# Weight chunks 8 to 19 loaded during the row stage, gathers issued five tiles ahead, row stores on ScalarE's queue

## The diff under test

Chunks 8 to 19 are loaded right behind chunks 0 to 7, four outstanding. The place of x's fp16 halves moves with `LOADED`, so it now overlaps the place of chunk 20. The load of `b2_all` goes ahead of the last confirmations. The four row stores are issued by ScalarE, on the queue that also carries the copy of x. Six gathers are issued before the first scatter, where there were four and a fifth right behind them, and later ones directly behind a scatter.

```diff
 AHEAD = 4
 POOL_SPLITS = 3
-LOADED = 2 * CPE
+LOADED = 5 * CPE
...
 RING = 6
-GATHERED = 4
...
-            for n in range(len(STORES)):
-                store_rows(n)
+            sp.dma_start(b2_all[:, :, :], b2.partition_broadcast(P)).then_inc(ld_b2, 16)
             for q in range(CPE):
                 confirm(q, LOADED // CPE)
...
             load_chunk(LOADED // CPE, 0)
             load_chunk(LOADED // CPE, 1)
-            sp.dma_start(b2_all[:, :, :], b2.partition_broadcast(P)).then_inc(ld_b2, 16)
...
-            for i in range(GATHERED):
+            for i in range(RING):
                 gather(i)
             pool.wait_ge(experts_known, 1)
             used = load_used(pool)
             for i in range(SLOT_TILES):
-                if_used(pool, used, i + GATHERED, lambda: gather(i + GATHERED))
                 if_used(pool, used, i, lambda: scatter(i))
+                if i >= 1:
+                    if_used(pool, used, i + RING - 1, lambda: gather(i + RING - 1))
...
+            def store_rows(n):
+
+                t, end = STORES[n]
+                act.wait_ge(rows_ready, end)
+                act.dma_start(both_rows[t * P:end * P, 0:D].rearrange("(t p) d -> p t d", p=P),
+                              xf[:, t:end, :]).then_inc(rows_stored[n], 16)
+
             for t in range(TT):
                 act.wait_ge(rows_ps, t + 1)
                 a.mul(xf[:, t, :], ps_rows[t % 4], 1.0 / WSCALE).then_inc(rows_ready, 1)
                 if t in HIGH_AFTER:
                     high(B + HIGH_AFTER.index(t))
+                for n, (_, end) in enumerate(STORES):
+                    if t + 1 == end:
+                        store_rows(n)
```

More of the change, by code:

```diff
@@ L333, in confirm @@
                 sp.sem_inc(landed, 1)
[L335 to L340, removed]
             for q in range(CPE):
```

## The computation

```python
def _L0_cond_ref(x, y, weight, mask, bias):      # x (2, 1024, 256), y (2, 8)
    masked_w = weight * mask[None, :, :]         # weight (8, 256, 256)
    w_bot = jnp.einsum('bg,got->bot', y, masked_w)
    return jnp.einsum('bnt,bot->bno', x, w_bot) + bias
def _L0_ffn_ref(x, gate_w, gate_b, w1, b1, w2, b2):   # 8 experts, H = 1024, D = 256
    xf = x.reshape(-1, d)
    top1 = jnp.argmax(xf @ gate_w.T + gate_b, axis=-1)
    out = jnp.zeros_like(xf)
    for e in range(n_experts):
        h = jax.nn.relu(xf @ w1[e].T + b1[e])
        y = h @ w2[e].T + b2[e]
        out = out + jnp.where((top1 == e)[:, None], y, 0)
    return out.reshape(b, s, d)
x = x + _L0_ffn_ref(_L0_cond_ref(...), ...)
```

## The kernel as it stood

| | before |
|---|---|
| median of the runs | 191.62 us |
| the profiled execution's own time | 191.46 us |
| span of its profile | 189.7 us |
| TensorE busy | 156.7 us (83%) |
| VectorE busy | 129.4 us (68%) |
| ScalarE busy | 107.4 us (57%) |
| GpSimd busy | 80.0 us (42%) |
| mean granted clock of TensorE | 0.933 |
| time of packets, SyncE's queue q1 | 36.6% of 16 engines' span |
| time of packets, ScalarE's queue q10 | 3.8% |
| time of packets, GpSimd's queue q0 | 10.4% |

### Profiler output for the unedited kernel

One profiled execution on the slowest core, in us unless ns is written; L12 is line 12 of the kernel. 1 busy time (PEld: TensorE's weight loads), 2 busy tenths in 40 slices (PEclk: granted clock), 3 DMA queues, 4 the chain that ended last, 5 costly groups with the idle time before them and its releaser, 6 DMA issues.

```text
span 189.7 us, 6163 instructions
## 1 busy us (share of the span) xinstructions
PE 156.7 (83%) x1768; PEld 133.8 (71%) x1769; DVE 129.4 (68%) x228; ACT 107.4 (57%) x188; POOL 80.0 (42%) x72
## 2 busy tenths in 40 slices
PE   0084998936968999999995998999999999999730
PEld 0023757823338999899994997999999998888620
DVE  0399498999469989999998976988562442562200
ACT  0610784781038797899886877887564346462100
POOL 2197499920770005542377353664424234222120
PEclk9998559997596999999999999999999999999995
DMA  4999989570379667687858776002222211001000
GB/s 99 360 415 408 408 276 341 190 253 1 105 224 401 241 235 238 233 248 218 260 206 259 271 241 214 25 32 87 74 57 86 61 64 54 31 21 41 3 31 1
DMA packets 13754, 33.26 MB, mean 175 GB/s; under 512 B 2588, under 2 KB 6812, under 8 KB 13601
## 3 DMA queue, kind: packets, MB, share of 16 engines
q1 hardware_dynamic: 8272, 24.39, 36.6%
q0 software_dynamic: 2688, 6.30, 10.4%
q10 hardware_dynamic: 2768, 2.26, 3.8%
HBM read 30.06 MB, written 6.95 MB: 195 GB/s over the span
## 4 chain that ended last, share of the span: by engine, by line
PE 42%; DMA 6%; issue 4%; POOL 2%; DVE 2%; DVEq 1%; ACT 1%; ACTq 1%; POOLq 0%
PE psum L925 21%; PE psum L909 19%; DMA rows_in<-both_rows,tok_of_slot 6%; POOL out L430 2%; PE psum L897 2%; DVE rows_in L743 1%; ACT wsp L505 1%; DVE hT L738 1%; DVE xs L730 0%; ACT hT L539 0%; DVEq L270 0%; ACTq L505 0%; DVEq L280 0%; ACTq L281 0%; DVE wsp L628 0%
## 5 line engine op out<-in xcount | busy, mean ns | idle before, releaser
L909 PE MATMUL psum<-xs,stage 128*128 128x128 f16 x1008 | 61.3, 222 | 2.3 <-DVE xs L730 2.2
L909 PEld LDWEIGHTS psum<-xs,stage 128*128 128x128 f16 x1008 | 59.3, 99 | 3.4 <-issue 2.9
L925 PE MATMUL psum<-wsp,hT 128*128 x504 | 58.5, 273 | 1.6 <-issue 1.3
L430 POOL DMA_INDIRECT out<-rows_in,tok_of_slot x21 | 24.5, 1167 | 76.1 <-DVE rows_in L743 73.2
L925 PEld LDWEIGHTS psum<-wsp,hT 128*128 128x128 f16 x504 | 47.4, 98 | 8.5 <-issue 2.6
L738 DVE SCALAR_TENSOR_TENSOR hT<-psum,hT 128x512 f16<-128x512 f32 x42 | 27.1, 684 | 13.3 <-ACT hT L539 13.2
L425 POOL DMA_INDIRECT rows_in<-both_rows,tok_of_slot x21 | 29.1, 1385 | 15.5 <-issue 14.7
L628 DVE SCALAR_TENSOR_TENSOR wsp<-wsp x25 | 29.6, 1222 | 5.1 <-ACT wsp L505 4.4
L524 ACT ACTIVATE psum<-b_col 128x1024 f32 x21 | 21.3, 1016 | 19.2 <-PE psum L886 11.9
L505 ACT ACTIVATE wsp<-wsp x25 | 25.1, 1049 | 3.7 <-issue 2.6
L539 ACT ACTIVATE hT<-psum 128x512 f16<-128x512 f32 x42 | 22.6, 583 | 5.0 <-PE psum L909 5.0
(11 more groups left out here) (109 smaller groups left out, 117.2 us busy)
## 6 DMA issues: line engine op xcount, KB each, us to landing
wsp<-w_all SPq DMA_DIRECT2D x32, 512.0 KB, 5.1
wsp<-cond_w SPq DMA_DIRECT2D x4, 512.0 KB, 7.1
wsp<-x_t SPq DMA_DIRECT2D x2, 1024.0 KB, 11.1
both_rows<-x_rows ACTq DMA_DIRECT2D x1, 2048.0 KB, 8.5
b_all<-b SPq DMA_DIRECT2D x1, 1024.0 KB, 9.2
both_rows<-stage SPq DMA_DIRECT2D x1, 768.0 KB, 3.7
both_rows<-stage SPq DMA_DIRECT2D x1, 640.0 KB, 3.3
both_rows<-stage SPq DMA_DIRECT2D x1, 384.0 KB, 2.9
```

What stands on the lines that cost most here:

```text
L430: g.indirect_dma_start(out, token(i), res[:, i % RING, :], None, bounds_check=TOK - 1, oob_is_err=False).then_inc(stored[i % RING], 16)
L909: last = t_.matmul(o, w1s[:, b, w:w + P], xs[:, b, xp, k * P:(k + 1) * P], start=False, stop=(c % 4 == 3 and k == KD - 1 and wp == 1), ski ...
L925: last = t_.matmul(ps_y[b], hT[:, b, hp, c * P:(c + 1) * P], w, start=False, stop=(c == KH - 1 and w is low), skip_group_check=True)
```

## A guess before measuring

From about 55 us on TensorE was taken to bound the kernel, its start set by the hand-over before it. 191.6 - 2.9 (waits for gathered rows) + 6 (late stores) = 194.7 us, range 189.0 to 200.0.

## On the chip

The edit cost 1.9% of the run time.

| | before | after |
|---|---|---|
| median of the runs | 191.62 us | 195.31 us |
| the profiled execution's own time | 191.46 us | 195.78 us |
| span of its profile | 189.7 us | 194.0 us |
| TensorE busy | 156.7 us | 156.8 us |
| mean granted clock of TensorE | 0.933 | 0.911 |

The changed kernel is slower: the ratio of the times is 1.0191, with a 95% interval of 1.0164 to 1.0217. TensorE does the same work in the same busy time; the difference is waiting.

The account below looks back on a forecast made before the run.

Parts of the forecast that it names:

- queues alternate by packet: DMA engines beside the early chunks: copy's 128 packets per engine take 23 us, ending near 49; stores near 55, gathers 8 us late.
- 131 ns: Forecast time of one weight packet on a DMA engine, 20 to 45 us before the change, against 49 ns for the copy's.
- The price of 6 us: Hand-over before the tiles: copy of x and row stores land late beside 6.3 MB of weights, so gathers start late; 6 us.
- the queues share by work: DMA engines beside the early chunks: pure sharing by work gives about half of the 8 us delay of the gathers.
- little of it hidden: Hand-over before the tiles: little of the 6 us taken for the late gathers is hidden.
- The credit of 2.9 us: Tiles from about 55 us on: gathers behind TensorE's three waits no longer share the engines with weights; 2.9 us won.
- the later stream of chunks: Weight chunks loaded beside the tiles: with twelve chunks in early, this stream ends near 85 us.
- The other side named in the forecast: Hand-over: idle engine time absorbs the early chunks, stores land before 46.8 us, leaving 188.7 us; faster by over 0.5%: 0.28.

## Looking back

### Why the prediction was right

**The main cause.** The twelve weight chunks were moved into the time in which the copy of x and the row stores run, and these became late: the first gather, which waits for both, started at 58.33 us and not at 47.86. With the chunks and the load of b2 taken out of that stretch and the rest of the change kept, the kernel took 191.88 us (ratio to before 0.9981, interval 0.994 to 1.0021). With the same chunks issued only behind the stores, and b2 ahead of them, it took 189.01 us (0.9835, interval 0.9757 to 0.9913). The whole change took 195.31 us, against 191.62 us (1.0191).

**The mechanism, that queues alternate by packet: right, as far as the counts show it.** The forecast put a 49 ns packet of the copy in turn with a 131 ns weight packet and let the copy land at about 49 us and the stores at 55. They landed at about 51.8 and 57.2 us. Its 131 ns were too small: the packets that it divided by hold some 144 under 512 B (of 160 on all queues), and without these the same rows give about 165 ns. While the copy ran beside the chunks, 1466 weight packets and 1801 of the copy went out in 20 us, but 6.01 and 1.84 MB. In that time a weight packet took 76.0% x 16 x 20 us / 1466 = 166 ns and one of the copy 47 ns. So 128 turns are 27 us if each holds a whole weight packet, and 23 us at the four to five that were counted; 26.6 us were measured, between the two. When the chunks were cut into 1 KB packets, the copy took 14.5 us. The Trainium skill's page "DMA: Bandwidth & Descriptors", section "Queues, rings and completion order", says that an engine goes round the queues that have work, a packet at a time. The counts agree roughly with that rule; whether a packet of that page is one packet of the profile, no run here shows.

**The price of 6 us: near the measured 6.95, in part by luck.** The forecast worked out that the gathers start 8 us late if packets alternate, and half of that if the queues share by work. It took 6, "little of it hidden". The first gather came 10.5 us later (47.86 to 58.33), the first transposes 8.2 us (54.78 to 62.93), the third tile's 6.95 us. So the delay was larger than either figure, and a third of it, 3.5 us, was hidden; the two errors nearly cancel. The first 2.3 us were hidden because before the change TensorE did not wait for the first gathered rows: 6.9 us lay between the first gather and its transposes, and after the change 4.6. The other 1.2 us come from the first two tiles: before, TensorE waited 2.2 us there for the halves of the gathered rows, and after the change not for these, but 0.8 us for the second tile's rows.

**The credit of 2.9 us: right.** With fewer chunks to load beside the tiles, TensorE's waits for gathered rows behind the first two tiles fell from 2.9 to 0.3 us. From the third tile's transposes to the last tile's the time fell from 104.25 to 101.58 us, which is 2.67 us. The new order of the gathers alone, with the chunks loaded late, left 3.4 us of these waits, so the gain comes with the chunks. The forecast let the later stream of chunks end near 85 us; its last chunk was issued only at 94.5 us and landed 4.9 us later (before, it was issued at 114.0), as this stream starts with the late gathers. The credit came nevertheless: the long waits of the kernel before, 2.0 and 0.6 us, stood at 103.6 and 115.5 us, when it had ended.

**The sum.** Forecast: -2.9 + 6 = +3.1 us, for 194.7 us. Measured at the same two places: -2.67 + 6.95 = +4.28 us in the spans of the two traces, and 3.69 us between the medians.

**What the forecast did not see: ScalarE held at the issue.** It counted the stores' place behind the copy, but not that two store issues would hold ScalarE for 5.73 and 5.92 us, and through it TensorE for 7.4 us and the token numbers for 4.3 us. The traces show no part of the end that this set. The token numbers were ready 7.4 us before the first gather all the same. The last store landed 5.4 us behind the copy, and 128 packets of 47 ns, the stores' share of one DMA engine, are 6.0 us: the stores followed the copy as fast as they could go, and an earlier issue would not have brought them forward. This is worked out, not tested by a run. With the stores on GpSimd's queue ScalarE was not held and the token numbers were back at 46.80 us, and the kernel still took 194.75 us (1.012): the copy landed at 56 us, and the first gather came only 1.4 us earlier.

**The other side named in the forecast.** That the engines' idle time would absorb the chunks was wrong for this order of the work: from 20 to 45 us the DMA engines went from 262 to 396 GB/s and had no time left. Before, the two queues took 74% of these 25 us, so about 6.5 us were free, while 6.3 MB at 396 GB/s need 16 us. It came true in another order, with the chunks behind the stores, in the time in which the engines had stood idle before. There 189.01 us was measured, near the 188.7 us named; of the gain over before, the two traces show 1.5 us.

### What to carry to other kernels

Before a bulk load is moved into time in which DMA engines seem to have room, look for small-packet transfers in the same stretch that something waits for: here their landing time was near the number of their packets on one DMA engine times the sum of one packet of each busy queue (27 us worked out beside 4 KB packets and 26.6 measured, 12.6 and 14.5 beside 1 KB packets), not what the share of bytes would give. Place the load in the gap behind them, and check what is queued behind the load itself: here b2 behind twelve chunks cost 5.8 us of TensorE, more than the whole gain.

### What the runs showed of the hardware that was not expected

In these runs a DMA issue could hold the engine that issues it. With the copy of x crawling on the same queue, two store issues on ScalarE took 5.73 and 5.92 us; with the copy at its usual pace, an issue of the same store took 0.40 us. Beside chunks in 1 KB packets, with the copy landing in 14.5 us, it took 0.42 us. The last store's issue, at 50.87 us, took 0.37 us, though the copy landed only at 51.8. What sets the limit, the number of packets still waiting in the queue or something else, was not tried.

A third busy queue slowed the copy further: with the stores on GpSimd's queue, the copy of x needed 30.8 us where it had needed 26.6 us. With the early chunks taken out, copy and stores together went out on ScalarE's queue in 4176 packets for 4.19 MB, 1.0 KB each; the stores on GpSimd's queue took 576 packets for 2.10 MB, 3.6 KB each.
